# Patch stage of a three-block vision tower: order of its first loads, of its weight rounding, of its bias folds and of ScalarE's table loads

**Profile.** One profiled execution on the slowest core, in us unless ns is written; L12 is line 12 of the kernel. 1 busy time (PEld: TensorE's weight loads), 2 busy tenths in 40 slices (PEclk: granted clock), 3 DMA queues, 4 the chain that ended last, 5 costly groups with the idle time before them and its releaser, 6 DMA issues. The chain is left out here.

```text
span 1141.8 us, 28181 instructions
## 1 busy us (share of the span) xinstructions
PE 1075.7 (94%) x10524; PEld 908.6 (80%) x10524; DVE 745.6 (65%) x1585; ACT 591.9 (52%) x1065; POOL 497.1 (44%) x703
## 2 busy tenths in 40 slices
PE   6999998999998999997999987998999989999997
PEld 5988897878887888884777776755788868899987
DVE  4667775378887587764777765862888864445533
ACT  0333233278786456545777755753788843322231
POOL 3456655267776311215666651211777750210110
PEclk8999999799999999999999999999999999999999
DMA  9743342113331111100000003861232311322321
GB/s 251 188 160 106 96 136 85 42 57 100 105 93 51 42 36 55 55 28 1 3 3 2 3 3 105 255 206 49 70 116 86 100 44 55 82 63 56 75 67 42
DMA packets 99899, 90.56 MB, mean 79 GB/s; under 512 B 19142, under 2 KB 93449, under 8 KB 98762
## 3 DMA queue, kind: packets, MB, share of 16 engines
q1 hardware_dynamic: 93386, 82.73, 24.8%
q10 hardware_dynamic: 6400, 6.29, 1.6%
HBM read 54.26 MB, written 34.73 MB: 78 GB/s over the span
## 5 line engine op out<-in xcount | busy, mean ns | idle before, releaser
L224 PE MATMUL patch_ps_patch<-front_patch_w,patch_raw 128*128 128x192 f32 x384 | 66.8, 332 | 10.2 <-DMA patch_raw<-in_patches 10.2
L224 PEld LDWEIGHTS patch_ps_patch<-front_patch_w,patch_raw 128*128 128x128 f32 x384 | 64.2, 194 | 11.1 <-DMA patch_raw<-in_patches 8.0
L527 POOL TENSOR_TENSOR patch_hT_low<-patch_hT,patch_hT_high 128x512 fp32r<-128x512 f32 x48 | 65.6, 1385 | 14.3 <-DVE patch_hT_high L575 14.1
L224 PE MATMUL last_ps_f<-weights_fc,last_hT 128*128 128x192 f32 x384 | 67.0, 328 | 0.8 <-ACT last_hT L1938 0.8
L224 PEld LDWEIGHTS last_ps_f<-weights_fc,last_hT 128*128 128x128 f32 x384 | 62.2, 190 | 2.6 <-ACT last_hT L1938 1.7
L1938 ACT ACTIVATE last_hT<-last_ps_h,weights_ffn_shift 128x512 f32<-128x512 f32 x48 | 33.1, 690 | 57.6 <-PE last_ps_h L270 57.6
L1966 POOL TENSOR_TENSOR last_rstd<-last_vare,last_power 128x4 f32<-128x4 f32 x8 | 8.1, 1013 | 122.9 <-DVE last_vare L1999 122.9
L886 POOL TENSOR_TENSOR tok_probs<-tok_probs,tok_rtotal 128x768 f32<-128x768 f32 x32 | 47.1, 1471 | 26.8 <-DVE tok_rtotal L937 26.2
L886 POOL TENSOR_TENSOR ffn_probs<-ffn_probs,ffn_rtotal 128x768 f32<-128x768 f32 x32 | 47.1, 1472 | 26.6 <-DVE ffn_rtotal L937 26.5
L497 ACT ACTIVATE patch_hT<-patch_ps_h,weights_ff_b 128x512 f32<-128x512 f32 x48 | 33.1, 690 | 48.7 <-PE patch_ps_h L270 42.6
L1422 POOL TENSOR_TENSOR mlp_x2b<-weights_group_x,weights_ff_b 128x192 f32<-128x192 f32 x32 | 19.1, 600 | 83.4 <-DVE mlp_h L1478 83.4
(11 more groups left out here) (318 smaller groups left out, 3365.6 us busy)
## 6 DMA issues: line engine op xcount, KB each, us to landing
patch_raw<-in_patches SPq DMA_DIRECT2D x8, 1536.0 KB, 7.9
scratch_y<-front_yT ACTq DMA_DIRECT2D x16, 384.0 KB, 8.3
weights_part_xs<-scratch_y SPq DMA_DIRECT2D x16, 384.0 KB, 3.5
scratch_zn<-router_znT SPq DMA_DIRECT2D x16, 384.0 KB, 3.6
weights_part_xs<-scratch_zn SPq DMA_DIRECT2D x16, 384.0 KB, 3.5
ffn_res<-scratch_zb SPq DMA_DIRECT2D x16, 200.0 KB, 2.7
scratch_x<-patch_x SPq DMA_DIRECT2D x8, 384.0 KB, 3.0
tok_res<-scratch_x SPq DMA_DIRECT2D x16, 192.0 KB, 2.6
```

What stands on the lines that cost most here:

```text
L224: last = pe.matmul(out, a, b, start=(n == 0), stop=(n == len(lhs) - 1))
L527: pool.tensor_tensor(hT_low[:, k, :], hT[:, k % HRING, :], hT_high[:, k, :].bitcast(F32), ALU.subtract).then_inc(h_low, 1)
```

**Starting point.**

- time, median of 3 runs: 1153.92 us (1147.58 to 1154.11)
- the profiled execution's own time, and its span: 1143.55 us, 1141.8 us
- TensorE busy (matmul): 1075.7 us, 94% of the span
- VectorE / ScalarE / GpSimd busy: 745.6 / 591.9 / 497.1 us
- mean granted TensorE clock: 0.985 of full
- TensorE idle for the patches' transfers: 10.2 us in 2 waits, the longest 7.7 us
- ScalarE table loads: 7, 1.28 us each
- last MLP product of turn 7 ends: 187.25 us
- last MLP product of the patch phase ends: 208.88 us
- VectorE's last split of the y tile begins, takes: 211.14 us, 0.69 us
- a load of a part of y, issue to landing (median): 3.5 us

**Reference program.**

```python
x = einsum('bchpwq,dcpq->bhwd', xp, patch_w) + patch_b      # 768 inputs per token, 192 outputs
x = layernorm(x.reshape(B, -1, D), ln_g, ln_b) + sinusoidal_pe(N, D)
identity = x
x = gelu(x @ ff1_w + ff1_b) @ ff2_w + ff2_b                  # 192 -> 768 -> 192
x = sparse_attn(x) + identity                                # the next phase begins here
...
# last block: its layers follow a layernorm with bias ln_b, so each has the constant  ln_b @ W + b
xa = ln(x, ln1_g, ln1_b); q = xa @ wq.T + bq; ...
xf = ln(h, ln2_g, ln2_b); ff = gelu(xf @ fc1_w.T + fc1_b) @ fc2_w.T + fc2_b
```

**Modification.**

- The first group of patches comes in four transfers of 128 tokens, each with a semaphore of its own; the second group is loaded right behind it, ahead of the MLP weights. The small constants are issued from ScalarE's queue.
- In turns 0 and 1 all four patch tiles come first, before the transposes of the turn. The rounding of the MLP weights (`high`) moves to ScalarE, and the `low` parts move from VectorE's turn 0 to its turn 1.
- The stores of y move from ScalarE's queue to SyncE's, in its order with the other transfers.
- The bias columns are made at the opening of the last turn (turn 8), in a bank of PSUM that the patch product no longer uses; behind the last turn there are 16 filler products in place of the columns with 6.
- A one-element activation loads ScalarE's table early in the phases.

```diff
+def load_table(act, w, n, function):
+    act.wait_ge(w["probe_set"], 1)
+    wait(act, w["probed"], n)
+    act.activation(w["probe"][:, 1:2], w["probe"][:, 0:1], function).then_inc(w["probed"], 1)
...
                 start_loads(sp, w, "patch_w")
-                sp.dma_start(raw[:, 0, :, :], patches[0]).then_inc(raw_loaded[0], 16)
-                start_loads(sp, w, "patch")
+                for t in range(TILES):
+                    sp.dma_start(raw[:, 0, :, span(t, P)], patches[0][:, :, span(t, P)]).then_inc(tile_loaded[t], 16)
+                sp.dma_start(raw[:, 1, :, :], patches[1]).then_inc(raw_loaded[1], 16)
                 start_loads(sp, w, "ff")
-                def turn(i, par, active):
-                    if active(0) and not (isinstance(i, int) and i == 0):
-                        wait(sp, patched, TILES * (i - 1))
-                        sp.dma_start(raw[:, par, :, :], patches[i]).then_inc(raw_loaded[par], 16)
-                    if isinstance(i, int) and i == 1:
-                        for which in ("tok", "cos", "ffn"):
-                            start_loads(sp, w, which)
-                    if active(1):
-                        wait(sp, placed, TILES * i)
-                        sp.dma_start(x1_dram[i - 1], x1[:, :, :]).then_inc(x1_stored, 16)
-                sweep_pairs(sp, GROUPS, 1, turn)
+                def load_patches(i):
+                    sp.wait_ge(patched, TILES * (i - 1))
+                    sp.dma_start(raw[:, i % 2, :, :], patches[i]).then_inc(raw_loaded[i % 2], 16)
+                load_patches(2)
+                for which in ("tok", "cos", "ffn"):
+                    start_loads(sp, w, which)
+                for i in range(1, GROUPS + 1):
+                    sp.wait_ge(placed, TILES * i)
+                    sp.dma_start(x1_dram[i - 1], x1[:, :, :]).then_inc(x1_stored, 16)
+                    if 2 < i + 1 < GROUPS:
+                        load_patches(i + 1)
+                    sp.wait_ge(y_ready, 2 * i)
+                    for a in range(2):
+                        sp.dma_start(y_dram[2 * (i - 1) + a], yT[:, :, span(a, PART)].bitcast(F32)).then_inc(y_stored, 16)
...
+                def fold_columns():
+                    pe.wait_ge(w["done"]["ffn"], w["counts"]["ffn"])
+                    pe.wait_ge(evacuated, TILES * GROUPS)
+                    for at, name, norm, c0, rows in jobs:
+                        last = layer(pe, ps_patch[0][0:rows, at:at + 1],
+                                     [w[name + "_raw"][0:feature_rows(c), c, c0:c0 + rows] for c in range(2)],
+                                     [w[norm + "_b"][0:feature_rows(c), c:c + 1] for c in range(2)])
+                    last.then_inc(cols_mm, 1)
                 def turn(i, par, active):
                     if active(0):
-                        wait(pe, raw_loaded[par], 16 * (i // 2 + 1) if isinstance(i, int) else 8 * (i - par) + 16)
-                        patch_tile(i, par, 0)
-                        patch_tile(i, par, 1)
+                        if par == 1:
+                            wait(pe, raw_loaded[1], 16 if isinstance(i, int) else 8 * (i - par) + 16)
+                        elif not isinstance(i, int):
+                            wait(pe, raw_loaded[0], 8 * i)
+                        for t in range(TILES if isinstance(i, int) else 2):
+                            if isinstance(i, int) and i == 0:
+                                pe.wait_ge(tile_loaded[t], 16)
+                            patch_tile(i, par, t)
                     if isinstance(i, int) and i == 1:
                         keep_warm(pe, idle, ps_h[0], 12)
+                    if isinstance(i, int) and i == GROUPS:
+                        fold_columns()
...
-                    if active(0):
+                    if active(0) and not isinstance(i, int):
                         patch_tile(i, par, 2)
...
-                pe.wait_ge(w["done"]["ffn"], w["counts"]["ffn"])
-                pe.wait_ge(gelued, KM * GROUPS)
-                jobs = [(R_IN_COL, "r_in", "r_ln", 0, P), *((QK_COL + c, "ffn_qkv", "ln1", c * P, P) for c in range(3)),
-                        *((FC1_COL + m, "fc1", "ln2", m * P, P) for m in range(KM)),
-                        *((V_COL + c, "ffn_qkv", "ln1", 2 * DIM + c * HALF, HALF) for c in range(2))]
-                for n, (at, name, norm, c0, rows) in enumerate(jobs):
-                    if n % 2 == 0:
-                        stay_warm(pe, w, ps_h[1], 1)
-                    last = layer(pe, ps_h[0][0:rows, at:at + 1],
-                                 [w[name + "_raw"][0:feature_rows(c), c, c0:c0 + rows] for c in range(2)],
-                                 [w[norm + "_b"][0:feature_rows(c), c:c + 1] for c in range(2)])
-                last.then_inc(cols_mm, 1)
+                stay_warm(pe, w, ps_h[1], 16)
             @block.scalar
             def _(act):
+                start_loads(act, w, "patch")
+                load_table(act, w, 0, ACT.Gelu_apprx_tanh)
                 act.wait_ge(w["done"]["ff"], w["counts"]["ff"])
+                act.activation(w["ff1_high"][:, :, :], ff1_raw, ACT.Copy).then_inc(high_cast, 1)
                 def turn(i, par, active):
                     if active(1):
...
                             wait(act, turned, 2 * (i - 1) + c + 1)
                             wait(act, hidden, KM * (i - 1))
                             split_high(act, xT, ps_t, c).then_inc(xt_high, 1)
+                        if isinstance(i, int) and i == 1:
+                            for n, chunks in enumerate((slice(0, TILES), slice(TILES, KM))):
+                                act.activation(w["ff2_pair"][:, chunks, 0, :], ff2_raw[n], ACT.Copy).then_inc(high_cast, 1)
                         for k in range(KM):
                             wait(act, hidden, KM * (i - 1) + k + 1)
                             wait(act, h_low, KM * (i - 1) + k + 1 - HRING)
...
                         act.activation(yT[:, 0, :], ps_y[0][:, :], ACT.Identity, bias=w["ff2_col"][:, 0:1]).then_inc(y_high, 1)
                         act.wait_ge(rest_summed, i)
                         act.activation(yT[REST:P, 2, :], y_rest[REST:P, :], ACT.Copy).then_inc(y_high, 1)
-                        wait(act, y_ready, 2 * i)
-                        for a in range(2):
-                            act.dma_start(y_dram[2 * (i - 1) + a], yT[:, :, span(a, PART)].bitcast(F32)).then_inc(y_stored, 16)
                 sweep_pairs(act, GROUPS, 1, turn)
...
                         measure(i, 0)
                         measure(i, 1)
+                        if isinstance(i, int):
+                            measure(i, 2)
+                            measure(i, 3)
+                    if isinstance(i, int) and i == 1:
+                        dve.wait_ge(high_cast, 1)
+                        dve.wait_ge(w["done"]["ff"], w["counts"]["ff"])
+                        dve.tensor_tensor(w["ff1_low"][:, :, :], ff1_raw, w["ff1_high"][:, :, :].bitcast(F32),
+                                          ALU.subtract).then_inc(weight_split, 1)
                     if active(1):
                         for c in range(2):
                             wait(dve, xt_high, 2 * (i - 1) + c + 1)
                             wait(dve, hidden, KM * (i - 1))
                             split_low(dve, xT, ps_t, c).then_inc(xt_ready, 1)
                     if active(0):
-                        measure(i, 2)
-                        measure(i, 3)
+                        if not isinstance(i, int):
+                            measure(i, 2)
+                            measure(i, 3)
                         wait(dve, measured, TILES * i + TILES)
                         dve.tensor_scalar(vare[:, :], mv[:, :, 1], EPS, None, ALU.add).then_inc(varied, 1)
+                    if isinstance(i, int) and i == 1:
+                        for n, chunks in enumerate((slice(0, TILES), slice(TILES, KM))):
+                            dve.wait_ge(high_cast, 2 + n)
+                            dve.tensor_tensor(w["ff2_pair"][:, chunks, 1, :], ff2_raw[n], w["ff2_pair"][:, chunks, 0, :].bitcast(F32),
+                                              ALU.subtract).then_inc(ff2_split, 1)
+                        dve.wait_ge(ff2_split, 2)
+                        dve.tensor_copy(ff2_rest[:, :, :, :], w["ff2_pair"][:, :, :, P:DIM].bitcast(F32)).then_inc(ff2_split, 1)
                     if active(1):
                         wait(dve, y_mm, i - 1)
                         for k in range(KM):
...
                         for t in range(TILES):
                             dve.tensor_scalar(xr[:, t, :], xr[:, t, :], mv[:, t, 0:1], rstd[:, t:t + 1],
                                               ALU.subtract, ALU.mult).then_inc(normed, 1)
-                    if isinstance(i, int) and i == 0:
-                        dve.wait_ge(w["done"]["ff"], w["counts"]["ff"])
```

(32 more changed lines are left out.)

**Effect.** Change in run time: +0.6%.

The changed kernel took 1151.16 us (median of 20 runs, 1147.49 to 1163.44) against 1147.89 us (median of 20, 1140.41 to 1154.47) for the kernel before in runs beside it. The ratio on record is 1.006, with a 95% interval of 1.0032 to 1.0088, which is 3.7 to 10.1 us of 1147.89; the two medians alone differ by less, 3.3 us or 1.0028. The profiled execution took 1154.87 us, with a span of 1153.1 us; the one before had 1143.55 and 1141.8. Both kernels scatter over some 15 us from run to run, so places inside the trace say more than a single span does.

A forecast was written before the change was run, and what follows sets the result against it. The change was taken to act at the patch phase's two ends, TensorE's steady turns having no gap. Terms -5.5 + 0.5 + 7 - 5.4 - 1.5 - 1.3 sum to -6.2, so about 1147.5 us, between 1140 and 1154.

The forecast's parts named there:

- within 1%: Whole kernel: time within 1% of before, chance 0.74; faster by over 1% had 0.22, slower by over 1% 0.04.
- The opening: Start of the patch phase: second group lands near 17 us, first MLP product near 32 instead of 37.65, 5.5 us gained.
- VectorE's later splits: Patch phase, after the earlier MLP start: VectorE's later splits may give back half a microsecond.
- The first group in pieces: Start of the patch phase: with the first group loaded in pieces, its products end near 13 us.
- The columns in the last turn: Opening of the last turn: columns take 7 to 9.5 us, 2 us of it free; that turn's MLP starts about 7 later.
- the mean grant of 0.62: Kernel before, end of the patch phase: mean clock grant of 0.62, placed behind the twelve columns.
- The end: Last product to window phase: y split, two stores and reload, about 8.3 us in place of 13.7, 5.4 gained.
- a better clock at the window phase's start: Window phase's first products: they should find a better clock, another 1.5 us gained.
- The tables: Five table loads of 1.28 us leave their places, mostly where TensorE has other work: 1.3 us gained in all.

**Why the prediction was wrong.**

The forecast was 1147.5 us, 6.4 us under the 1153.92 us known then, with 1140 to 1154 as the range. 1151.16 us lies in it, and within 1% was the likeliest case. But the kernel became slower by 0.6%, against a forecast gain of that size. The forecast had the window phase, which follows the changed patch phase, start 3.4 us sooner; it started 4.1 us later. Of the 7.5 us between the two, about 6 are the opening with the later splits (5.0 gained in the forecast, 1.0 lost in the trace), about 1 is the columns and 0.4 the end.

**The main cause.** The window phase starts 4.1 us later (226.72 against 222.62 us). With the twelve bias columns now made at the opening of the patch phase's last turn, that turn's MLP starts 8.95 us later, and their leaving the end gave back only 5.0. It was no more because the change also put the stores of y into SyncE's queue: the reload of y that the window phase begins with now queues behind the last two of them. With the columns alone moved, on the kernel before, the window phase began 5.9 us behind the last product and the time was 0.9936 of before; with the y stores moved too it began 9.4 us behind it and the time was 0.9994. With the reload put ahead of the last stores in the changed kernel the distance fell from 8.9 to 5.9 us and the ratio from 1.006 to 1.0033. The distances show the wait. The times don't show it by themselves, as the intervals of each pair overlap (0.9896 to 0.9975 with 0.9956 to 1.0031, and 1.0032 to 1.0088 with 0.9988 to 1.0077). And nothing made up for this loss, since the gain forecast for the opening did not come.

**The opening: 5.5 us expected, none came.** This is the step that failed by most. The forecast took the second group's landing (right: expected near 17 us, 17.64 in the trace) for the time at which its four tiles could run through. Only two banks of PSUM hold the product, so the third tile waits for the eviction of the first, that writes a tile that GpSimd read until 24.87 us for the group before. TensorE stood idle for 3.5 us and came back to the lower clock: 24 passes took 7.22 us at a mean grant of 0.56, in place of 4.17 at 1.00. Measured: the first MLP product at 37.87 us against 37.65 before and 32 forecast. With a second tile for that one turn it stood at 33.24 us, and the gain of 4.6 us was still there at the start of the window phase (4.5). In the kernel before, the second group came so late (first product at 24.61 us), and its third tile stood behind the transposes, that this wait never ended last.

**VectorE's later splits: half a microsecond lost was expected, 0.7 measured.** From the first MLP product to the transposes of the last turn but one the changed kernel took 131.5 us against 130.8; no run shows that it was the splits. With the columns at the end a wait ahead of the last turn's MLP would have taken this up, and with the columns in that turn it counts.

**The first group in pieces: near 13 us expected for its last product, 17.4 measured.** The first of four transfers landed no sooner than the single one had: issued at 1.24 us, it let the first product start at 9.36 us, and the whole group, issued at 1.25 us, at 8.88, though five small loads had left for ScalarE's queue. The Trainium skill, DMA: Bandwidth & Descriptors, in "Issuing engines are not separate DMA queues", says that transfers run on the same 16 engines whichever engine starts them, and interleave. The traces fit this, and no run tests it alone: the patch weights took 4.8 us to land in the changed kernel and 4.3 to 4.4 in three others with this opening, against 4.0 to 4.3 in the four with the small loads in SyncE's queue. This miss cost nothing by itself, since the second group landed only 0.24 us after TensorE was done with the first.

**The columns in the last turn: right in kind, 7 us forecast, 8.0 measured.** The last turn's MLP starts 8.95 us later, 1.0 of it from the turns before. The columns took 9.25 us, within the 7 to 9.5 forecast, and the transposes behind them took 1.97 us in place of 1.06 and the 28 fillers 4.72 in place of 3.29. In two other pairs of kernels that differ by the columns' place alone they pushed the turn back by 9.2 us (194.45 to 203.69) and 9.4 us (194.74 to 204.18). The forecast placed the mean grant of 0.62, read between 210 and 220 us of the kernel before, behind the columns; they ran until 220.6 us there, so it is the grant during them.

**The end: 8.3 us forecast from last product to window phase, 8.8 measured** (226.72 less 217.94). This term was sized nearly right and included the reload behind the stores, and so it hid what the trace offered: with the reload ahead of the last stores the window phase starts 3.1 us closer to the last product. Another 1.5 us were counted for a better clock at the window phase's start. They did not come: 5.1 us of waiting for the reload left the first products at the lower clock, 0.42 us each as before, with a granted clock of 0.50 in their first 2.3 us, which is the level of 1.2 GHz. The Trainium skill, TensorE: Matmul & The Clock Gate, in "Part 1: The HAM clock gate", says that the array falls to 1.2 GHz when idle and that activity releases it. The trace agrees for this wait. With the reload out of the way TensorE waited 2.0 us and the first products took 0.28 us at a granted clock of 1.00, the full level of 2.4 GHz.

**The tables: 1.3 us forecast, none measured.** Alone on the kernel before, the early loads gave a ratio of 0.9992 (0.9963 to 1.0022), and the phases that have one changed by -0.7 to +0.4 us. Each of 1.28 us had been covered by work of the other engines. The Trainium skill, ScalarE: Activation LUTs, in "What ACT_TABLE_LOAD costs", gives about 1283 ns for the load itself, which is what the trace has.

**What stays open.** Of the measured 6.9 us (0.6% of 1147.89; 3.3 us by the medians) the later start explains 4.1. The kernel with the columns and the y stores moved also starts its window phase 3.2 us later than before, and its time was 0.9994 of before (0.9956 to 1.0031), so places and times don't go together one to one; the moved weight rounding was never run by itself. In the two profiled executions the cosine and router phases took 6.9 us more with unchanged products. But the one before is among its kernel's shorter runs (1143.55 us, median 1147.89) and the changed one among its longer ones (1154.87, median 1151.16), so this need not be in the medians. The length goes with the granted clock: over eight traces the stretch from the cosine phase's first product to the router's first transposes took 191.7 to 202.5 us, shortest with the clock full in its first 30 us and longest with a mean of 0.54. Early table loads are not the reason (191.8 us with them alone). Whether the changed kernel meets the low clock there more often than the one before was not settled, nor where the columns alone gained 0.64%, since the one profiled execution of that kernel was a long one, 1154.48 us, among runs of mostly 1138 to 1143.

**What to carry to other kernels.**

When a store moves to another queue, look at what already stands behind it there: here a reload of data that had been ready for over 100 us was held by two stores that it did not need, and the loss appeared only once the work that had covered it was moved away. Before counting an earlier load as a gain, follow the next resource that the work needs, here two PSUM banks and a single tile that the previous group still held. And the products of one column placed ahead of a turn were paid for twice here, in their own time and in the lower clock of what followed.

**What the runs showed of the hardware.**

TensorE had no gap in its records while it made the columns (9.30 of 9.30 us busy from 188.2 us on), and still the mean granted clock there was 0.70. In the kernel before, eight passes of one column took 1.21 us at the full level and 1.96 at the lower, and in the last turn 24 passes took between 5.32 and 6.18 us in five traces. So here being busy in the profile was not enough to keep the clock, and where in the columns it falls differs by run. No run changed the width of the passes alone, so that the single column is the reason stays likely and not shown.

An identical opening gave 36.66, 37.87 and 38.06 us for the first MLP product in three executions, since the idle time of 3.5 to 3.9 us ahead of the third tile was followed by 5.85, 7.22 or 7.02 us for the same 24 passes, which take 4.17 us at the full clock. This wait on TensorE had a price of 1.7 to 3.1 us beyond its length, and that price varied by over 1 us from run to run.
